# Filter rows of a two-layer graph network: fourteen staging buffers, 128-row transfers, headers by VectorE, earlier filter jobs

## The diff under test

Staged rows lose their stored header: `w_table` holds 128 rows of 512 values per column, in one transfer each way, and VectorE copies the six header values from SBUF before it adds the bias. The ring has fourteen buffers with one semaphore to a pair; eight of them lie in memory that other work frees, and change place once. ScalarE waits, half-way through the gelu, for scatters out of buffers that the gelu overwrites. Six store buffers take the place of three. Thirty filter jobs come ahead of the quads, ten of them among the five value products, and the other ninety are spread over the quads. The split of the maxima into three bfloat16 parts is also written straight into its final place by VectorE.

```diff
-    EARLY_JOBS, QUAD_JOBS = 10, 5
-    WS = 3
+    VALUE_JOBS, EARLY_JOBS = 10, 30
+    WS = 6
-    SR = 7
+    SR = 14
...
-        w_table = dram("w_table", [EC, EP, SW])
+        w_table = dram("w_table", [EC, P, FW])
...
-            a, b = [min(EARLY_JOBS + (2 * k + half + n) * QUAD_JOBS // 2, len(JOBS)) for n in range(2)]
+            a, b = [EARLY_JOBS + (2 * k + half + n) * (len(JOBS) - EARLY_JOBS) // (2 * QUADS0) for n in range(2)]
...
-                    for a, b in pieces(EP):
-                        sp.dma_start(w_table[c, a:b, W1:SW], w_st[c % WS][a:b, :]).then_inc(S(f"st_w{c % WS}"), 16)
-                    for a, b in pieces(EP):
-                        sp.dma_start(w_table[c, a:b, 0:W1], pack[1][a:b, c, :]).then_inc(S("st_heads"), 16)
+                    sp.dma_start(w_table[c, :, :], w_st[c % WS]).then_inc(S(f"st_w{c % WS // 2}"), 16)
...
             for c in range(EC):
-                if c == SR - 1:
+                if c >= SR and c % 2 == 0:
+                    sp.wait_ge(*scattered(c - SR))
+                if c == len(stage_kept):
+                    sp.wait_ge(S("agg_closed"), 1)
+                if c == 2 * SR + len(stage_kept):
+                    sp.wait_ge(S("wo_mm"), NT)
+                    sp.wait_ge(S("tr_ps"), len(WO_STEPS))
                     sp.wait_ge(S("padded"), 16 * PADS)
-                if c >= SR:
-                    sp.wait_ge(S(f"scattered1_{c % SR}"), 16 * (c // SR))
-                for a, b in pieces(EP):
-                    sp.dma_start(stage[c % SR][a:b, :], w_table[c, a:b, :]).then_inc(S(f"staged{c % SR}"), 16)
+                sp.dma_start(stage(c)[:, W1:SW], w_table[c, :, :]).then_inc(staged(c)[0], 16)
...
             for f in range(FT):
+                if f == FT // 2:
+                    for c in range(SR + len(stage_kept), 2 * SR, 2):
+                        act.wait_ge(*scattered(c))
                 act.wait_ge(S("w1_mm"), f + 1)
...
-                    dve.wait_ge(S(f"staged{c % SR}"), 16 * EDGE_PIECES * (c // SR + 1))
-                    rows_c = stage[c % SR][0:EP, W1:SW]
+                    dve.wait_ge(*staged(c))
+                    dve.tensor_copy(out=stage(c)[0:EP, 0:W1].bitcast(U16), in_=heads[:, c, :].bitcast(U16))
+                    rows_c = stage(c)[0:EP, W1:SW]
...
-                add_bias(range(6 + 2 * t, 8 + 2 * t))
+                add_bias(range(6 + 3 * t, 9 + 3 * t))
...
-            add_bias(range(16, EC - 24))
+            add_bias(range(21, EC - 24))
...
-            add_bias(range(EC - 24, EC - 16))
+            add_bias(range(EC - 24, EC - 14))
...
-                if t < 4:
-                    add_bias(range(EC - 16 + 4 * t, EC - 12 + 4 * t))
+                add_bias(range(min(EC - 14 + 5 * t, EC), min(EC - 9 + 5 * t, EC)))
...
             for t in range(NT):
-                if t >= 4:
-                    pe.wait_ge(S("v_rows"), t - 3)
                 for k in range(KT):
-                    ins = pe.matmul(PS[:, 2 * (t % 4), :], ht[:, k, t * P:(t + 1) * P], wqkv[:, k, 2 * D:],
+                    ins = pe.matmul(PS[:, v_bank(t), :], ht[:, k, t * P:(t + 1) * P], wqkv[:, k, 2 * D:],
                                     start=(k == 0), stop=(k == KT - 1))
                 ins.then_inc(S("v0_mm"), 1)
+                filter_jobs(range(VALUE_JOBS * t // NT, VALUE_JOBS * (t + 1) // NT))
```

More of the change, by code:

```diff
@@ L9, in gnn_two_layer_kernel @@
     BF16 = mybir.dt.bfloat16
+    U16 = mybir.dt.uint16
     ALU = mybir.AluOpType
@@ L116, in gnn_two_layer_kernel @@
         gelu_t = ARENA[:, :].rearrange("p (f n) -> p f n", f=FT)
-        PACK1_AT = FT * D - EC * (W1 + NRBF)
+        F20_AT = FT * D - EC * NRBF
+        heads = sb("heads", [EP, EC, W1])
         W1_PIECES, W2_PIECES = FD // D, 6
-        carve = region(PART2[:, 0:PACK1_AT])
+        carve = region(PART2[:, 0:F20_AT])
         raw0 = carve(2 * EC * H, parts=EP).rearrange("p (a c h) -> p a c h", a=2, h=H)
@@ L127, in gnn_two_layer_kernel @@
         pack = [carve(EC * W0, parts=EP).rearrange("p (c w) -> p c w", w=W0),
-                PART2[0:EP, PACK1_AT:PACK1_AT + EC * W1].rearrange("p (c w) -> p c w", w=W1)]
-        f20 = PART2[0:EP, PACK1_AT + EC * W1:].rearrange("p (c f) -> p c f", f=NRBF)
+                heads[:, :, :]]
+        f20 = PART2[0:EP, F20_AT:].rearrange("p (c f) -> p c f", f=NRBF)
         keyf = carve(2 * EC, parts=EP).rearrange("p (k c) -> p k c", k=2)
@@ L133, in gnn_two_layer_kernel @@
         cum = carve(NBM * EC, parts=EP).rearrange("p (t c) -> p t c", c=EC)
-        carve = region(PART2[:, 0:PACK1_AT])
+        carve = region(PART2[:, 0:F20_AT])
         OTf = carve(PAIRS * P, BF16)
-        cm3 = carve(PAIRS * 6 * H, BF16).rearrange("p (c q z h) -> p c q z h", q=3, z=2, h=H)
-        cm_parts = carve(3 * H * PAIRS, BF16).rearrange("p (q h c) -> p q h c", q=3, h=H)
-        cm_rest = carve(H * PAIRS).rearrange("p (h c) -> p h c", h=H)
+        cm3_all = carve(PAIRS * 6 * H, BF16)
+        cm3 = cm3_all.rearrange("p (c z q h) -> p c z q h", q=3, z=2, h=H)
+        w_st2 = carve(3 * FW)
+        cm_rest = carve(H * PAIRS).rearrange("p (c h) -> p c h", h=H)
         carve = region(ARENA)
@@ L158, in gnn_two_layer_kernel @@
         assert 2 * H * PAIRS <= 4 * D
-        WP = sb("WP", [P, 2 * EP + WS * FW])
+        WP = sb("WP", [P, 2 * EP + 3 * FW])
         carve = region(WP)
         f20_t = carve(2 * EP, parts=4 * NRBF).rearrange("p (r n) -> p r n", r=2)
-        w_st = [carve(FW) for _ in range(WS)]
+        w_st = [carve(FW) for _ in range(3)] + [w_st2[:, n * FW:(n + 1) * FW] for n in range(3)]
         SMALL = 4 * KT + FT + 2 * KT + 1
-        small_rows = w_st[0][0:SMALL, 0:P]
+        assert len(w_st) == WS
         carve = region(WO[:, :, :].rearrange("p k n -> p (k n)"))
@@ L232, in gnn_two_layer_kernel, with homes @@
         kept += [MAXIMA[:, n * 2 * C:(n + 1) * 2 * C] for n in range(2 * SW // (2 * C))]
[L233 to L236, removed]
+        def homes(*places):
+            return [home[:, n * SW:(n + 1) * SW] for home, count in places for n in range(count)]
+        pad_rows = WP[:, 2 * SW:3 * SW]
+        stage_kept = homes((SLOTS, 2), (MAXIMA, 2), (WP, 2))
+        stage_early = homes((ARENA[:, FT * NP - 8 * SW:], 8))
+        stage_late = homes((WO[:, :, :].rearrange("p k n -> p (k n)"), 3), (HN, 4)) + [pad_rows]
+        assert len(stage_kept) + len(stage_early) == len(stage_kept) + len(stage_late) == SR and 8 * SW <= 8 * NP
         O = sb("O", [P, 4, P])
+        small_rows = O[0:SMALL, 0, :]
         ident_b = sb("ident_b", [P, P], BF16)
@@ L271, in gnn_two_layer_kernel, with v_bank @@
         VB = (6, 0, 2)
+        def v_bank(t):
+            return (0, 2, 4, 1, 3)[t]
         def OB(t):
@@ L335, in mx_rows @@
         def mx_rows(b):
-            return logit[:, 2 * QB * b:2 * min(QB * (b + 1), PAIRS), :].rearrange("p (c z) h -> p c (z h)", z=2)
+            return logit[:, 2 * QB * b:2 * min(QB * (b + 1), PAIRS), :]
         def mx_bank(b):
@@ L351, in w_stored @@
         def w_stored(b):
-            return 32 * len(range(b, EC, WS))
+            return 16 * len([c for c in range(EC) if c % WS // 2 == b])
         def w_buf(c):
@@ L369, in unit, with stage, staged, scattered @@
             return w_buf(c)[:, 3 + i:4 + i]
-        def scattered_from(b):
-            return 16 * len(range(b, EC, SR))
+        def stage(c):
+            n = c % SR
+            if n < len(stage_kept):
+                return stage_kept[n]
+            return (stage_early if c // SR < 2 else stage_late)[n - len(stage_kept)]
+        def staged(c):
+            return S(f"staged{c % SR // 2}"), 32 * (c // SR + 1)
+        def scattered(c):
+            return S(f"scattered1_{c % SR // 2}"), 32 * (c // SR + 1)
         def x_landed(c):
@@ L383, in quad_jobs @@
         def quad_jobs(k, half):
-            a, b = [min(EARLY_JOBS + (2 * k + half + n) * QUAD_JOBS // 2, len(JOBS)) for n in range(2)]
+            a, b = [EARLY_JOBS + (2 * k + half + n) * (len(JOBS) - EARLY_JOBS) // (2 * QUADS0) for n in range(2)]
             return range(a, b)
-        LATE_JOBS = range(min(EARLY_JOBS + QUADS0 * QUAD_JOBS, len(JOBS)), len(JOBS))
         def v_landed(c):
@@ L459, in _ @@
             sp.dma_start(brow[:, 2 * D:], A["L1_gnn_bf2"][0:FW].rearrange("(a n) -> a n", a=1).to_broadcast([P, FW])).then_inc(S("ld_b2rows"), 16)
-            sp.wait_ge(S("packed"), 2)
             store_filters(range(EARLY_JOBS))
@@ L472, in _ @@
                     store_filters(quad_jobs(q, half))
-            store_filters(LATE_JOBS)
             sp.wait_ge(S("job_ps"), len(JOBS))
@@ L476, in _ @@
             sp.wait_ge(S("mx_mm"), PAIRS)
-            for b in range(WS):
+            for b in range(WS // 2):
                 sp.wait_ge(S(f"st_w{b}"), w_stored(b))
-            sp.wait_ge(S("st_heads"), 16 * EDGE_PIECES * EC)
             w2_dram = A["L0_gnn_W2"].rearrange("(f p) n -> p f n", p=P)
@@ L485, in _ @@
             for c in range(EC):
```

(61 more changed lines are left out.)

## The program it belongs to

```python
# layer 0: attention over edges, then the feed-forward block
a  = sum(q[src] * k[dst]) + dist_attn + path_attn          # per edge and head
e  = exp(a - segment_max(a, dst)[dst])
h1 = x + segment_sum(v[src] * (e / segment_sum(e, dst)[dst]), dst) @ Wo + bo
x1 = h1 + gelu(layer_norm(h1) @ W1 + b1) @ W2 + b2
# layer 1: one filter row of 512 values per edge
h  = softplus(f_ij @ Wf1 + bf1) - log(2)
W  = (h @ Wf2 + bf2) * rcut_ij[:, None]                     # the filters
agg = segment_sum(products of x_in[idx_j], unit vector, W, idx_i)
```

## Where the time went without the edit

| | |
|---|---|
| time, median of 3 runs (lowest to highest) | 902.81 us (901.81 to 903.49) |
| profiled execution: time, span | 906.6 us, 904.9 us |
| busy: PE, DVE | 702.9 us (78%), 571.0 us (63%) |
| busy: ACT, POOL | 316.1 us (35%), 501.1 us (55%) |
| DMA | 101977 packets, 167.59 MB, mean 185 GB/s |
| chain that ended last, by engine | PE 29%, DVE 20%, DMA 20%, POOL 14%, issue 7%, SyncE's queue 5%, ACT 5% |

### Its profile

The page is one execution under the profiler, slowest core; times in us unless marked ns, Lnnn a source line. Parts: engine busy times, 40 slices in busy tenths (PEclk is TensorE's granted clock), DMA queues, the critical chain, the costliest instruction groups (busy, mean ns, idle before and its releaser), DMA issues.

```text
span 904.9 us, 10187 instructions
## 1 busy us (share of the span) xinstructions
PE 702.9 (78%) x2807; PEld 402.9 (45%) x2807; DVE 571.0 (63%) x1462; ACT 316.1 (35%) x706; POOL 501.1 (55%) x561
## 2 busy tenths in 40 slices
PE   0199885799988749999879998039946888888996
PEld 0166432455544425555447763014423333333785
DVE  7932635677664477898663233234417999999764
ACT  0124624577765640000232120000005676776012
POOL 5777776777775037777444445542417666675000
PEclk9999898799998969999989999559977999999999
DMA  8311984466679579866566777776489888743001
GB/s 271 75 5 41 330 231 120 94 170 163 157 201 338 151 218 355 255 187 182 165 190 159 200 214 194 192 193 170 109 275 378 292 290 299 242 142 100 1 1 58
DMA packets 101977, 167.59 MB, mean 185 GB/s; under 512 B 40700, under 2 KB 44614, under 8 KB 100672
## 3 DMA queue, kind: packets, MB, share of 16 engines
q1 hardware_dynamic: 60656, 96.17, 33.6%
q0 software_dynamic: 37616, 68.90, 28.6%
q10 hardware_dynamic: 3650, 1.87, 0.8%
HBM read 106.38 MB, written 60.31 MB: 184 GB/s over the span
## 4 chain that ended last, share of the span: by engine, by line
PE 29%; DVE 20%; DMA 20%; POOL 14%; issue 7%; SPq 5%; ACT 5%; ACTq 0%; DVEq 0%; POOLq 0%
POOL slots_dram L565 11%; PE PS L1463 8%; PE PS L1521 6%; DMA w_table<-WP 4%; DMA WP<-w_table 4%; PE PS L1564 4%; DMA slots_dram<-WP,pos 4%; PE PS L1316 3%; DVE ARENA L1243 3%; SPq L491 3%; DVE ARENA L1231 3%; DVE ARENA L1234 2%; DVE ARENA L1239 2%; POOL ARENA L616 2%; ACT WP L682 2%
## 5 line engine op out<-in xcount | busy, mean ns | idle before, releaser
L1551 PE MATMUL PS<-ARENA,O 128*128 128x512 f32 x168 | 94.4, 644 | 38.9 <-ACT ARENA L807 32.2
L565 POOL DMA_INDIRECT slots_dram<-BIG,pos x80 | 96.3, 1204 | 34.6 <-issue 28.2
L1316 PE MATMUL PS<-wf,WO 128*125 128x512 f32 x160 | 87.7, 656 | 15.5 <-ACT WP L682 14.1
L580 POOL DMA_INDIRECT logit<-s_table,gidx x88 | 84.0, 954 | 28.3 <-issue 26.5
L1463 PE MATMUL PS<-ARENA,O 128*128 128x512 f32 x176 | 97.1, 645 | 0.4 <-DVE ARENA L1131 0.4
L1068 DVE TENSOR_REDUCE MAXIMA<-PS 128x8 f32<-128x1024 f32 x44 | 53.9, 1224 | 50.0 <-PE PS L1396 47.5
L606 POOL DMA_INDIRECT slots_dram<-WP,pos x33 | 41.1, 1246 | 68.8 <-DVE WP L1120 53.0
L1521 PE MATMUL PS<-BIG,ARENA 128*128 128x512 f32 x160 | 72.0, 605 | 0.9 <-ACT ARENA L773 0.9
L682 ACT ACTIVATE WP<-PS,rcut 125x512 f32<-125x512 f32 x80 | 55.3, 691 | 48.2 <-PE PS L1316 27.3
L1499 PE MATMUL PS<-BIG 128*128 128x320 f32 x256 | 70.6, 439 | 1.6 <-ACT BIG L767 1.6
L616 POOL DMA_INDIRECT ARENA<-x_table,BIG x49 | 51.9, 1059 | 24.1 <-DVE BIG L1220 14.2
(11 more groups left out here) (320 smaller groups left out, 1491.7 us busy)
## 6 DMA issues: line engine op xcount, KB each, us to landing
w_table<-WP SPq DMA_DIRECT2D x80, 224.0 KB
BIG<-slots_dram SPq DMA_DIRECT2D x49, 259.0 KB, 4.7
WP<-w_table SPq DMA_DIRECT2D x33, 226.6 KB
SLOTS<-w_table SPq DMA_DIRECT2D x24, 226.6 KB
MAXIMA<-w_table SPq DMA_DIRECT2D x23, 226.6 KB
BIG<-in_L_gnn_W_dram SPq DMA_DIRECT2D x16, 256.0 KB
s_table<-ARENA SPq DMA_DIRECT2D x3, 1280.0 KB, 9.4
s_table<-ARENA SPq DMA_DIRECT2D x3, 1220.0 KB, 9.6
```

Source lines behind the costliest of these rows:

```text
L565: pool.indirect_dma_start(out=slots_dram[0][:, :], out_offset=bass.IndirectOffsetOnAxis(ap=pos[:, 0, c:c + 1], axis=0), in_=pack[0][:, c, ...
L580: pool.indirect_dma_start(out=logit[:, c, :], out_offset=None, in_=s_table[:, :], in_offset=bass.IndirectOffsetOnAxis(ap=gidx[:, 2, c:c + ...
L1316: ins = pe.matmul(bank[0:EP, :], hid[g % 2][:, j * EP:(j + 1) * EP], wf2[:, :], start=True, stop=True)
L1551: pe.matmul(scatter_bank(tile), O[:, c % 4, :], M[:, c % 3, 0:4, :].rearrange("p m f -> p (m f)"), start=False, stop=False)
```

## Expected

It took waits around the quads (stores, TensorE idle ahead of them) and filter-row columns holding up the second feed-forward product as the limits: 902.8 - 18 - 32 = 852.8 us, predicted as 853 us, range 832 to 877.

## Measured

New time over old: 0.926, so faster.

The changed kernel takes 837.86 us (median of 4 runs, 834.1 to 848.04) against 903.15 us before: a ratio of 0.926, 95% interval 0.922 to 0.930, or about 65 us less. In a second set of runs, beside the experiments, it took 835.18 us (831.25 to 843.26) against 902.05 us (0.9238, 0.9200 to 0.9276). The 848.04 us of the first set are an execution in a slower state of the chip, which the ratio leaves out, and it is the one that was traced, so all rows of the changed kernel are from the second set. The execution traced there took 843.26 us (span 841.5 us); it is the slowest of its four and lies 8 us above their median, so the trace shows some microseconds more than a typical execution takes.

A forecast was written before the change was run, and what follows sets the result against it.

The forecast's parts named there:

- the first term of its sum: Stretch ahead of the quads and the quads: store buffers and moved filter jobs together take 18 us off.
- The front: Stage up to the end of the quads: fewer store waits and twenty jobs moved ahead, 18 us off together.
- Early jobs: Ahead of the quads: twenty moved jobs, roughly 22 us of TensorE work, perhaps 12 fitting idle time; the rest delays the first quad.
- All else ahead of the messages: In the quads: six buffers and one store per column remove most of ScalarE's 20.5 us wait for stores.
- The middle: Second feed-forward product, waiting behind columns of filter rows: fourteen buffers cut TensorE's 42.7 us stand, 32 us off.
- the 2.05 of the prediction: Columns of filter rows: fourteen buffers bring a column from 2.5 to 2.9 us to about 2.05 us, not to half.
- The remaining stand of 10 us: Ahead of the second product's second tile: some 10 us of TensorE's 42.7 us stand stay.
- 123 us after the messages: Middle: sixty columns of filter rows take 123 us after the messages.
- Fewer, equal transfers help a little: Columns of filter rows: fewer transfers of equal size help a little; no size of its own given.
- The prediction's way to a slower time: Deeper ring moves no column faster, its reuse wait holds the gelu, quads start 22 us later: about 920 us; slower: 0.03.
- The header copies: Columns on VectorE: copying the headers is small against VectorE's idle time.
- The last stage stays: Last stage of the kernel: no change in its time.

## Review

### Why the prediction was right, and where it was short

The direction and the two places were right, and 837.86 us lies inside the range of 832 to 877. The prediction named 853 us, 15 us too many; the step that failed in size is the first term of its sum. The main cause of the outcome is the depth of the ring of staging buffers: with at most eight columns in flight instead of fourteen, and nothing else changed, the kernel took 870.29 us instead of 835.18.

**The front: 18 us were taken off, 30.1 were measured.** The prediction reckoned that twenty of the jobs moved ahead of the quads were 22 us of TensorE's work, and that 12 of them fit into idle time, which leaves 6 for the store buffers. With ten early jobs instead of thirty, and the rest as changed, the first message came at 326.2 us. That splits the 30.1 us, from 338.1 to 308.0, into 18.2 and 11.9. Both sizes were off.
- Early jobs, 18.2 us instead of 12. TensorE's busy time in the quads is 134.5 of 144 us with ten early jobs (168 to 312 us) and 114.4 of 122 us with thirty (172 to 294 us), so 20 us of work moved, while the quads started only 5.8 us later. Some 14 us (an estimate, the difference of the two) went into time in which TensorE had stood; the rest of the 18.2 us was not separated. Against the kernel before, TensorE's busy time in the quads fell by 26 us (140.6 us, 157 to 321 us), but 6 of these are gone with ten early jobs too, on nearly the same number of matmuls (806, and 813 before). That fits the granted clock, 0.76 at the start of the quads before (157 to 180 us) and 0.98 over all of them with ten early jobs.
- All else ahead of the messages, 11.9 us instead of 6. It holds the six buffers and the single store; it was not taken apart further, and 2.1 us of the front gain lie between the last filter matmul and the first message (16.5 us before, 14.4 changed), where the maxima are split. With three store buffers instead of six, and thirty early jobs, the first message came 12.2 us later. Of that, 6.0 us are longer quads, as long as the prediction's 6; the other 5.9 us are a later start. The early jobs have to run ahead of the first store of a filter row, and with three buffers ScalarE stood there 11.3 us at a stretch: the two parts of the change need each other, which the prediction did not see.

**The middle: 32 us were taken off, about 30 were measured.** This is the largest part of the outcome, and its main cause is the depth of the ring. TensorE's stand ahead of the second product's second tile, where it waits for VectorE to get through the columns, fell from 42.7 to 9.5 us; with at most eight in flight it was 25.8. From the last message to the last matmul of the second product it is 223.8 us before, 193.6 in the changed kernel, and 219.6 when at most eight columns are in flight: 26.0 of the 30.2 us come back with the depth alone. During the first product a column took 2.1 us, near the 2.05 of the prediction, at 243 to 252 GB/s. Before, a buffer's turn of load, bias and scatter took 16 to 21 us (between loads into one group of buffers in the chain), and seven buffers shared it. With fourteen, most of the chain is SyncE's issuing at 0.87 to 0.90 of the DMA engines, and one turn of 24.8 us is left in it. That the transfers themselves set the rate then is the reading that fits; it was not tested.

**The remaining stand of 10 us, measured as 9.5, was partly luck.** The prediction gave sixty columns 123 us after the messages; 61 took 136 us (405.8 to 542 us; 169 us before, 435.4 to 604.8), as the rate fell to 2.5 us at the end. Its own 123 us would have left hardly any stand: 435 + 123 = 558 us, and before, TensorE's stand began at 561 us. The 10 us were an allowance without a row behind it, and the slower end of the columns about used it up. With ten early jobs the stand was 1.8 us. (A column moves 0.521 MB, 0.262 in and 0.259 out, not 0.515; this alters the rate by 1%.)

**"Fewer, equal transfers help a little" was too small.** With the loads put back into pieces of 112 and 13 rows the kernel took 852.46 us, some 17 us more than the changed kernel on another chip; with loads and stores in pieces, on the same chip, 853.76 us, 18.6 more. Two columns fewer in 72 us are in the trace of the first, and a wait of TensorE 3.8 us longer; why two pieces are slower was not found. The Trainium skill, DMA: Bandwidth & Descriptors, section "Why a DMA increments its semaphore by 16 and not by 1", says that a transfer started by SyncE is spread over the largest number of engines up to 16 that divides the outermost size of both its sides: 13 rows over 13, 112 or 128 over 16. By that rule the busiest engine has eight rows in either form, which by an estimate from it would leave the time as it is; no row here shows single engines, and the measured 17 us go against it as the full account.

**The rivals.** The prediction's way to a slower time, a ring that moves no column faster and holds the gelu while early jobs put off the quads, did not come: ScalarE waited only 3.6 us for the scatters half-way through the gelu, the first feed-forward product took 71.5 us instead of 70.2, and the quads were put off by 10.0, not 22 us. The header copies took 0.2 us each on VectorE, as said. "The last stage stays" holds nearly: from the last matmul of the second product to the end it is 245.7 us before and 242.1 changed.

**What the terms add up to.** 30.1 at the first message, 3.3 lost again up to the end of the first product, 33.0 gained in the second, 3.6 in the rest, make the 63.4 us of the spans. The parts undone one by one do not add up to the whole. By the times, eight in flight, ten early jobs, loads in pieces and three store buffers (35.1, 20.9, about 17 and about 14 us) make more than the 67 us between the two kernels timed side by side. By the traced spans (28.5, 7.3, 7.2 and 5.9 us) they make 49, less than 63.4. The parts depend on each other, and the execution traced of the changed kernel was the slowest of its four. So the ring's depth is the largest part either way, and the shares of the others are not settled: of the 18.2 us that the early jobs gave at the first message, 7.2 were left at the last matmul of the second product.

### What to carry to other kernels

A ring of buffers whose turn is load, compute and store gives one buffer per turn time over depth (20.2 us over eight, 2.5 us a column), as long as nothing else is the limit. A deeper ring can gain only what the DMA engines have left: here their share rose from 0.77 to 0.90 and a column went from 2.5 to 2.1 us, not to half. Work that is free to move belongs in the stretch where the busiest engine stands and the clock is low, but it brings its buffers and the order of the issuing queue with it. Size an idle stretch by the bottleneck engine's own busy time in windows, before and in the stage that follows, rather than by one waiter's row.

### What the runs showed of the hardware

- SyncE's issue of one 256 KB load took 0.32 us in the chain with eight columns in flight (0.41 to 0.80 by the medians of its buffers) and about 2 us with fourteen (0.88 to 2.2 by the medians), at a DMA share of 0.87 to 0.90. That the queue pushes back on the engine that issues is a reading that fits; it was not tested by itself, and the chain of the kernel before has issues of 1.1 to 2.7 us too, with seven buffers (504 to 513 us). The Trainium skill, DMA: Bandwidth & Descriptors, section "Issuing engines are not separate DMA queues", says that transfers started by different engines run on the same 16 DMA engines; the trace agrees as far as it goes, with SyncE's loads and GpSimd's scatters together at that share.
- With more columns in flight each load was slower: it took 8.0 to 10.5 us by the medians of its buffers (440 to 604 us) with fourteen and 5.3 to 6.4 us with eight (453 to 560 us), while the rate rose.
